# Choosing tokens per expert in two sets: the first set's rounds on VectorE between the attention work of images 4 to 7, each affinity row cut into two halves

## The diff under test

The 128 rows are dealt with in two sets: the 64 rows of images 0 to 3, and those of images 4 to 7. Each row of 1024 is laid on two partitions as halves of 512, so that a set again fills 128 partitions (`halves` for the first, `work` for the second). A round's three operations therefore run over 512 elements. For each half all 128 best are taken, in falling order, in 16 rounds (48 operations, `PICKS`); of two sorted lists of 128, one reversed, the larger at each place is kept (`join_halves`).

The first set's 48 operations stand in DVE's order during images 4 to 7, twelve in each: in images 4, 5 and 6 four at the last pair boundary and eight at the change of image; in image 7 four at each of its three pair boundaries. SP loads `halves` at the start of image 4, behind the first residual. In the experts' block DVE first joins the first set, then runs 16 rounds on the second and joins that.

The diff, cut to its core (allocations, semaphores and signatures left out):

```diff
+def pick_step(nc, dve, n, work, best, pos, picked):
+    r, kind = n // 3, n % 3
+    top = best[:, 8 * r:8 * r + 8]
+    if kind == 0:
+        if r > 0:
+            dve.wait_ge(picked, 2 * r)
+        nc.vector.max(top, work).then_inc(picked, 1)
+    elif kind == 1:
+        dve.wait_ge(picked, 2 * r + 1)
+        nc.vector.max_index(pos[:, 8 * r:8 * r + 8], top, work)
+    else:
+        nc.vector.match_replace(work, top, work, -1.0).then_inc(picked, 1)
...
                 load_residual(3)
+                if b == HB:
+                    for h in range(2):
+                        sp.dma_start(halves[HROWS * h:HROWS * h + HROWS, :], half_rows(aff_dram, 0, h)
+                                     ).then_inc(halves_in, 16)
...
-                        low_of_proj(b, p, next_statistics if p < 3 and not last else None)
+                        def next_pick(r):
+                            pick_a(12 * (b - HB) + (4 * (p - 1) + r if last else r))
+                        if p < 3 and not last:
+                            beside = next_statistics
+                        elif b >= HB:
+                            beside = next_pick
+                        else:
+                            beside = None
+                        low_of_proj(b, p, beside)
...
                     low_of_proj(b + 1, 0)
+                    if b >= HB:
+                        for n in range(4, 12):
+                            pick_a(12 * (b - HB) + n)
                     maximum(b + 1, 0)
...
-            sp.dma_start(work[:, 0, :], aff_dram.rearrange("b e n -> (b e) n")).then_inc(aff_in, 16)
+            for h in range(2):
+                sp.dma_start(work[HROWS * h:HROWS * h + HROWS, :], half_rows(aff_dram, HB, h)).then_inc(aff_in, 16)
...
+            def reverse_second_half(t, best, pos):
+                a, b = slice(0, HROWS), slice(HROWS, P)
+                nc.vector.tensor_copy(pos_r[a, t, :], pos[a, :])
+                nc.vector.tensor_copy(pos_r[b, t, :], pos[b, ::-1])
+                nc.vector.tensor_copy(best_r[a, t, :], best[a, :])
+                nc.vector.tensor_copy(best_r[b, t, :], best[b, ::-1]).then_inc(reversed_made, 1)
+            def join_halves(t):
+                dve.wait_ge(turned, 2 * t + 2)
+                # row_c = turned positions + first row numbers;  best_c = turned values
+                # diff = row_c of half 0 - row_c of half 1;  first = best_c of half 0 >= half 1
+                # gates = larger value;  diff = diff * first;  idx = diff + row_c of half 1
...
+            reverse_second_half(0, best_a, pos_a)
+            nc.vector.tensor_copy(base_f[:, :, :, :, :], base_i[:, :, :, :, :]).then_inc(base_f_made, 1)
+            join_halves(0)
+            dve.wait_ge(aff_in, 32)
+            for n in range(PICKS):
+                pick_step(nc, dve, n, work[:, :], best_b, pos_b, picked_b)
+            reverse_second_half(1, best_b, pos_b)
+            join_halves(1)
```

More of the change, by code:

```diff
@@ L84, with half_rows, attention @@
 NORMS = H - 1 + HEAD_BLOCKS
-def attention(nc, x, wT, b_row, b_col, gate, out, n2_dram, aff_dram, ident):
+HB = B // 2
+HALF = N // 2
+HROWS = HB * E
+PICKS = 3 * (CAP // 8)
+def pick_step(nc, dve, n, work, best, pos, picked):
[10 more added lines that the diff above has]
+        nc.vector.match_replace(work, top, work, -1.0).then_inc(picked, 1)
+def half_rows(aff_dram, first, h):
+    return aff_dram[first:first + HB, :, HALF * h:HALF * h + HALF].rearrange("b e n -> (b e) n")
+def attention(nc, x, wT, b_row, b_col, gate, out, n2_dram, aff_dram, ident, halves, best_a, pos_a):
     wqk_dram, wv_dram = split_weights_dram(nc)
@@ L692, in low_of_proj, with pick_a @@
                     last_lo.then_inc(ring_lo, 1)
+            def pick_a(n):
+                if n == 0:
+                    dve.wait_ge(halves_in, 32)
+                pick_step(nc, dve, n, halves, best_a, pos_a, picked_a)
             def maximum(j, s):
@@ L1053, in program @@
         idx = ctx.enter_context(nc.sbuf_tensor("idx", [P, E * B], U32))
+        halves = ctx.enter_context(nc.sbuf_tensor("halves", [P, N // 2], F32))
+        best_a = ctx.enter_context(nc.sbuf_tensor("best_a", [P, CAP], F32))
+        pos_a = ctx.enter_context(nc.sbuf_tensor("pos_a", [P, CAP], U32))
         gates = ctx.enter_context(nc.sbuf_tensor("gates", [P, E * B], F32))
@@ L1063, in _, with experts @@
                 pool.wait_ge(ident_made, 2)
-        attention(nc, x, wT, b_row, b_col, gate, out, n2, aff, ident[:, :])
+        attention(nc, x, wT, b_row, b_col, gate, out, n2, aff, ident[:, :], halves[:, :], best_a[:, :], pos_a[:, :])
         experts(nc, aff, w1, w2, b1, b2, out.rearrange("b n c -> (b n) c"), n2.rearrange("b n c -> (b n) c"),
-                ident[:, :], idx[:, :], gates[:, :])
-def experts(nc, aff_dram, w1, w2, b1, b2, out_rows, n2_rows, ident, idx, gates):
-    STEPS = CAP // 8
+                ident[:, :], idx[:, :], gates[:, :], best_a[:, :], pos_a[:, :])
+def experts(nc, aff_dram, w1, w2, b1, b2, out_rows, n2_rows, ident, idx, gates, best_a, pos_a):
     G = 4
@@ L1091, in experts @@
         y = sb("y", [P, 2, G, C])
[L1092 to L1097, removed]
+        work = sb("work", [P, HALF])
+        best_b = sb("best_b", [P, CAP])
+        pos_b = sb("pos_b", [P, CAP], U32)
+        best_r = sb("best_r", [P, 2, CAP])
+        pos_r = sb("pos_r", [P, 2, CAP])
+        base_i = sb("base_i", [P, 2, 2, HB, E], mybir.dt.int32)
+        base_f = sb("base_f", [P, 2, 2, HB, E])
+        best_c = sb("best_c", [P, 2, 2, HROWS])
+        row_c = sb("row_c", [P, 2, 2, HROWS])
+        first = sb("first", [P, 2, HROWS])
+        diff = sb("diff", [P, 2, HROWS])
         b2s = sb("b2s", [P, 2, C])
@@ L1209, in expert @@
                     scatter(e, k, g)
-            nc.gpsimd.iota(base_i[:, :, :], pattern=[[N, B], [0, E]], base=0, channel_multiplier=0
-                           ).then_inc(base_made, 1)
+            for t in range(2):
+                nc.gpsimd.iota(base_i[:, t, :, :, :], pattern=[[HALF, 2], [N, HB], [0, E]], base=t * HB * N,
+                               channel_multiplier=0).then_inc(base_made, 1)
             for c in range(WCH):
@@ L1317, in expert @@
                             split_chunk(e + 1, 1 - k, 2 * KC - 1)
[L1319 to L1338, removed]
@@ L1392, in expert @@
                         prod.then_inc(p2_filled, 1)
-            pe.wait_ge(rows_made, 1)
-            nc.tensor.transpose(p2[:, 0, 0:P], posf[:, :], ident).then_inc(turned, 1)
-            nc.tensor.transpose(p2[:, 1, 0:P], top8[:, :], ident).then_inc(turned, 1)
+            for t in range(2):
+                pe.wait_ge(reversed_made, t + 1)
+                nc.tensor.transpose(p2[:, 2 * t, 0:P], pos_r[:, t, :], ident).then_inc(turned, 1)
+                nc.tensor.transpose(p2[:, 2 * t + 1, 0:P], best_r[:, t, :], ident).then_inc(turned, 1)
             for j in range(G):
```

40 lines of the change are left out of this document (34 added, 6 removed).

## What the kernel has to compute

```python
logits = jnp.einsum('bsd,de->bse', x, gate_weight)
affinity = softmax(logits, axis=-1).transpose(0, 2, 1)     # [8 images, 16 experts, 1024 tokens]
gating, index = jax.lax.top_k(affinity, 128)               # 128 tokens for each of 8 x 16 = 128 rows
x_in = take_along_axis(x, index)                           # gather the chosen tokens
x_e = gelu(x_in @ w1 + b1) @ w2 + b2                       # per expert, 512 -> 512 -> 512
out = out.at[index].add(gating * x_e)                      # scatter back, weighted
```

## Where the time went without the edit

| what | value |
|---|---|
| median of three runs | 3219.74 us |
| the profiled execution, own time | 3216.83 us |
| its span, first to last instruction | 3215.0 us |
| TensorE busy in the span | 3059.6 us (95%) |
| VectorE busy in the span | 2278.2 us (71%) |
| start of the experts' block | 2355.0 us from the span's start |
| first turn of gathered tokens on TensorE | 2428.7 us |

### Profiler output for the unedited kernel

The page is one execution under the profiler, slowest core; times in us unless marked ns, Lnnn a source line. Parts: engine busy times, 40 slices in busy tenths (PEclk is TensorE's granted clock), DMA queues, the critical chain, the costliest instruction groups (busy, mean ns, idle before and its releaser), DMA issues. The chain is left out here.

```text
span 3215.0 us, 49747 instructions
## 1 busy us (share of the span) xinstructions
PE 3059.6 (95%) x18114; PEld 2627.4 (82%) x18114; DVE 2278.2 (71%) x3481; ACT 1850.1 (58%) x3353; POOL 1093.1 (34%) x1112
## 2 busy tenths in 40 slices
PE   6999999999999999999999999999917999999998
PEld 5988889888888888887988889888816788888886
DVE  5887688688768877876888688587775655655653
ACT  4876678477657857774876678477612333333332
POOL 1225224322512351252225124322513444444443
PEclk9999999999999999999999999999968999999999
DMA  7122121321321132113123121311224666666564
GB/s 236 37 60 106 64 63 50 112 67 37 105 88 50 50 115 77 37 57 118 58 60 109 61 63 57 105 41 37 63 96 94 135 141 133 135 143 137 129 144 59
DMA packets 121438, 283.59 MB, mean 88 GB/s; under 512 B 22417, under 2 KB 30609, under 8 KB 110481
## 3 DMA queue, kind: packets, MB, share of 16 engines
q1 hardware_dynamic: 92560, 213.72, 20.1%
q0 software_dynamic: 28672, 67.13, 11.8%
HBM read 173.08 MB, written 74.15 MB: 77 GB/s over the span
## 5 line engine op out<-in xcount | busy, mean ns | idle before, releaser
L754 DVE TENSOR_TENSOR PT<-ring,PT 128x512 fp32r<-128x512 f32 x1024 | 676.5, 686 | 160.4 <-ACT PT L503 142.2
L503 ACT ACTIVATE PT<-ring 128x512 fp32r<-128x512 f32 x1024 | 582.7, 597 | 169.8 <-PE ring L876 87.2
L908 PE MATMUL O<-PT,V 128*128 128x256 f32 x4096 | 673.0, 289 | 0.0
L696 DVE TENSOR_REDUCE nmax<-S 128x1 f32<-128x1024 f32 x512 | 619.8, 1211 | 71.7 <-PE S L865 71.7
L876 PE MATMUL ring<-ident,prob 128*128 128x128 f32 x4096 | 614.1, 273 | 15.3 <-DVE PT L754 12.9
L908 PEld LDWEIGHTS O<-PT,V 128*128 128x128 f32 x4096 | 575.4, 189 | 40.2
L865 PE MATMUL S<-kd,qs 128*128 128x512 f32 x2048 | 599.0, 414 | 2.7 <-ACT prob L494 1.7
L494 ACT ACTIVATE prob<-S,nmax 128x1024 f32<-128x1024 f32 x512 | 571.3, 1116 | 36.4 <-DVE nmax L696 36.4
L432 POOL COPY oS<-oHL 64x256 f32<-64x256 f32 x256 | 100.9, 394 | 1282.3 <-ACT oHL L552 1276.3
L876 PEld LDWEIGHTS ring<-ident,prob 128*128 128x128 f32 x4096 | 463.9, 139 | 55.3 <-issue 49.5
L865 PEld LDWEIGHTS S<-kd,qs 128*128 128x128 f32 x2048 | 347.2, 189 | 50.5 <-issue 6.0
(11 more groups left out here) (115 smaller groups left out, 3457.7 us busy)
## 6 DMA issues: line engine op xcount, KB each, us to landing
kd<-kd SPq DMA_DIRECT2D x128, 256.0 KB, 3.6
wraw<-w_dram SPq DMA_DIRECT2D x32, 1024.0 KB, 7.3
wqk<-wqk_split SPq DMA_DIRECT2D x24, 1024.0 KB, 4.8
xt<-x_dram SPq DMA_DIRECT2D x16, 1024.0 KB, 7.5
Rs<-rinv_rows SPq DMA_DIRECT2D x56, 256.0 KB, 3.4
PT<-wv_split SPq DMA_DIRECT2D x7, 2048.0 KB, 8.9
oT<-x_dram SPq DMA_DIRECT2D x24, 512.0 KB, 3.3
out_dram<-oT SPq DMA_DIRECT2D x48, 256.0 KB, 8.3
```

Of the source, the lines that this page charges most:

```text
L503: nc.scalar.activation(PT[:, 0, u // 2 % 2, 4 * c:4 * c + 4, u % 2 * P:u % 2 * P + P], ring[:, k % 2, :].rearrange("p (m q) -> p m q", m=4 ...
L696: nc.vector.tensor_reduce(nmax[:, s:s + 1], S[:, s % 2, :], AX.X, ALU.max, negate=True).then_inc(max_done, 1)
L754: nc.vector.tensor_tensor(PT[:, 1, here[0], here[1], here[2]], ring[:, k % 2, :].rearrange("p (m q) -> p m q", m=4), PT[:, 0, here[0], her ...
L908: last_mm = nc.tensor.matmul(O[:, m % 2, 0:QC], V[:, t, head // 2, 2 * (head % 2):2 * (head % 2) + 2, :].rearrange("p h d -> p (h d)"), PT ...
```

## Expected

TensorE was taken to bound the images and the token choice alone the stretch behind them. Rounds -25.6, head +0.2, tail +1.45, moved rounds 0 gave -23.95 us, so 3195.8 us, range 3190.5 to 3200.5.

## On the chip

New time over old: 0.993, so faster.

The changed kernel takes 3197.17 us (median of four runs, 3195.15 to 3198.09) against 3219.89 of the kernel before (four runs, 3218.57 to 3221.18): 22.7 us less, a ratio of 0.993 with a 95% interval of 0.9914 to 0.9946. Forecast were 3195.8 us, or 24.0 less.

A forecast was written before the change was run, and what follows sets the result against it.

The forecast's parts named there:

- What bounds it: TensorE sets the time during the images; from 2355 to 2419 us the token choice alone does, taking 60.45 us.
- nothing else is late there: Experts' block: whatever the choice saves moves all experts forward; GpSimd's part of the first weights is done at 2374.0.
- Rival 2: Experts' block: second expert's weights, loaded only after GpSimd's unmoved end at 2374.0, give 12 us back; 3207.8 us, chance 0.03.
- The width: Sixteen rounds in the experts' block on 512 instead of 1024 elements: 0.534 us less per operation, 25.6 us saved.
- everything halves: Rounds in the experts' block: the operations' fixed part halves too, saving 30.2 us; time 3191.2 us, chance 0.04.
- the width doesn't count: Choice stays 60.45 us at half width, and picks overflow their gaps in the images; time 3229 us, chance 0.01.
- The moved rounds: 48 operations, 34.9 us of VectorE, fit its gaps at pair boundaries and changes of image in the images; cost nothing.
- rival 4: Images: moved picks are not hidden; all 48 exposed cost 34.9 us, 3230.7. Sign: block start moves over 2 us. Chance 0.03.
- The head: Start of the experts' block: second transfer and first set's join shift the first MAX8 by -0.4 to +0.4 us, taken +0.2.
- The tail: From the last round to GpSimd's first copy: extra copies and dependent steps add 1.45 us, bounds 1.1 and 2.5.
- GpSimd in the way: Experts' block: GpSimd's subtractions might lock out VectorE's picks, at most 9.86 us, 3205.7; judged unlikely, chance 0.02.
- a part is given back in the experts' block: Loading and splitting the second expert's weights outlasts the shortened wait, so 12 us come back; 3207.8 us, chance 0.03.

The follow-up runs named there:

- unmoved: Changed kernel with the first set's 16 rounds in the experts' block in front of its join, none in the images; 3231.38 us.
- no_rounds_left: Changed kernel without the second set's 16 rounds, its lists being the first 128 affinities of each half, positions 0 to 127; 3178.46 us.
- no_first_rounds: Changed kernel without the first set's 48 operations in the images, its lists fixed at positions 0 to 127, value 0; 3198.97 us.
- crowded: Changed kernel with the first set's 48 operations at three changes of image, 16 at each, none at pair boundaries; 3214.19 us.
- copies_in_pairs: Changed kernel with the four copies before TensorE's turn reordered: positions and values of the first 64 partitions, then of the others; 3195.32 us, single execution.
- again: The changed kernel run once more, unaltered; 3197.28 us.
- warm: Changed kernel plus 24 products on TensorE that nobody reads, between the second set's turn and the first gathered tokens; 3198.05 us.
- warm2: Changed kernel plus 36 idle products on TensorE from the second set's turn on, and 3 and 5 more between the tokens' turns; 3193.75 us.

## Afterwards

### Why the prediction was right

- **What bounds it.** Right. The choice was wholly on the path: sixteen rounds fell from 60.45 to 34.86 us and the gather followed. unmoved shows it from the other side (34.0 us put back in front of the second set). But "nothing else is late there" holds for the first 21 us only (no_rounds_left). And GpSimd's part of the first weights, taken to end at 2374.0 as before, ended at 2377.85 (2367.99 and 9.86): the block began 1.8 us later, and SP issued the first weights 1.14 us behind its start instead of 0.37, in 1.69 us instead of 0.43. Rival 2 rested on that end; GpSimd still waited 21.0 us for the choice.
- **The width.** 25.6 us forecast, 25.59 measured. The batch statistic was the right neighbour: 0.694 us against 0.695, 0.685 and 0.676. The rivals "everything halves" and "the width doesn't count" are both out.
- **The moved rounds.** Forecast at nothing, with 0.4 us left at the boundaries and 2.3 at the changes of image; measured 0.38 and 2.28, and the images as long as before. no_first_rounds confirms it, crowded shows where the cover ends. SP's two issues at the start of image 4 took 1.56 us, not 0.8 (1237.18), and no image got longer. The block began 1.77 us later than in the trace of before, where I had set 2 as the sign of rival 4; that time was lost ahead of the first row maximum (+1.89 in the table).
- **The head.** +0.2 forecast, +0.58 measured, outside its bound of +0.4. The join is hidden as said, though it took 3.3 us and not 3.0; the second transfer was issued 0.50 us behind the first and not 0.37 (the two issues took 1.09 us together) and landed 3.5 us after that, where 3.4 were taken.
- **The tail.** +1.45 forecast, +1.68 measured, within its bounds (1.1 and 2.5, by their own terms 1.2 and 2.4). The four copies start 0.23 us apart, not 0.14, and copies_in_pairs shows it where a copy goes to the other half of the partitions than the one before: +0.70 instead of +0.42. The steps behind them took 0.98 us more than before, where I had 1.03. Reading backwards costs nothing: 0.22 us like the forward copies. So the 0.17 us that I worked out from the Trainium skill ("Vector Engine (DVE) Microarchitecture Reference", section 5.2) for jumping sources do not arise at a step of minus one.
- **GpSimd in the way.** Didn't happen: the second set's FIND_INDEX8 average 0.685 us, and all sixteen lie between 0.684 and 0.689, beside GpSimd's subtractions and away from them.
- **What was missed.** The sum stopped at the gather and took all behind it as shifted whole. TensorE's clock comes back about 9.1 us after the first turn before (two traces), about 11.9 after (after 12.05, again 11.75, no_first_rounds and copies_in_pairs 11.9), and the first 48 products take 1.3 us longer. This, the head and the tail (+0.6 more than forecast) make 1.9; the medians fell short by 1.3 of the 24.0. The two traces fell short by 5.1: besides the 1.9, 1.9 ahead of the first row maximum and 1.3 in the loop over the experts, both of which move from run to run. My rival "a part is given back in the experts' block" so came true in a small way, by the clock and not by the second expert's weights.

The clock's term stood in none of the bounds of the sum; at 1.3 us it was small beside them. That it was small is luck: it hangs on when the gather comes, and in unmoved and crowded it had the other sign.

### What to carry to other kernels

Work on an engine with gaps is free only as long as each gap holds it; measure every gap at its own place, find an operation of like length that already stands in such a gap, and count the gap after that one. What overflows costs more than itself when TensorE runs dry: its clock falls and stays down for a while (in crowded 3.6 us of overflow cost 5.2 to 5.4). When a serial stretch is shortened, read what the engines behind it wait for next and in whose queue the first step stands: here another 34.9 us taken off gave 19.

### What the runs showed of the hardware

- TensorE fell to 1.2 GHz after 3.77 us without work in the images (crowded) and after a pause of 2.55 us followed by thinly placed turns (warm); with idle products up to the arrival and between the turns it stayed at 2.4 GHz (warm2). The rise behind the gather differs between kernels: 9.0 and 9.2 us after the first turn in two executions of the kernel before, 12.05 and 11.75 in two of the changed one, 8.9 in no_rounds_left, 4.1 in unmoved, 3.8 in crowded.
- Two small operations of VectorE on the same 64 partitions start 0.14 to 0.15 us apart, on alternating halves 0.22 to 0.24, with 0.21 to 0.22 us of duration in either case (here with a change of reading direction each time).
- The two transfers of 64 rows by 512 took 8.8 to 9.4 us to land at the start of image 4, among the image's loads, and 2.7 to 3.5 at the head of the experts' block, both in the changed kernel's trace.
- The gather's transfers landed 3.5 to 3.8 us after their issue with no weights on the way, and 5.0 to 7.7 beside a load of weights (no_rounds_left).
